# A decoder layer with routed experts: fill and step order changed, expert share applied before the scatter, last pass summed on TensorE and normalised on ScalarE

## Chip, cores and metric

One core of one Trainium2 chip runs the whole kernel as one program. The metric is device time in microseconds (us) of an execution, the median of the runs; lower is better.

## The reference, cut to what matters

The input x has 16 batch rows of 128 tokens, 256 wide. Three blocks follow each other, each with a residual and a LayerNorm:

```
x = layernorm(x + self_attn(x))            # per token: 16 heads attend to the 16 heads of the same token, RoPE
x = layernorm(x + cross_attn(x, ctx))      # 128 context rows per batch row, mask, its own layernorm on delta
scores = x @ router_w                      # 8 experts, top 2, the two weights renormalised
out_e  = (silu(x @ gate_e) * (x @ up_e)) @ down_e
x = layernorm(x + sum over the token's two experts of weight * out_e)
```

All matrix products are in float32. The sum of the last line is what the last pass of the kernel computes.

## The kernel before

A tile is the 128 tokens of one batch row (`P` = 128 partitions), so there are 16 tiles (`B`). The kernel is written for each engine by itself, with semaphores between them, and has four stages.

**Fill and steps.** The function `step(tP, tO, tQ, tB, tD, tE)`, written once for every engine, works on six tiles at once, each in another phase: projection (tP), layout of q and k through device memory (tO), self-attention (tQ), first LayerNorm and cross-attention scores (tB), cross-attention values and second LayerNorm (tD), routing (tE). Step j has tP = j+4 down to tE = j-1. Steps -4 to 1 are the fill and are written out; steps 2 to 11 are a hardware loop (`Fori`) on PE, DVE, ACT and POOL (SP: 2 to 10); the rest is the tail, written out. In a step, each engine runs its instructions in the written order, and the order around the change is this:

- SP issues nearly all DMAs. In a step: `x2_all` (L300), `x_in` of the next tile, which waits for `r1_done` (L304), four loads each of `q_heads` (L311) and `k_blk` (L316), then `da`, `ctxT_in`, `v_blk`, `attn` and `xT_in` (L340). Between steps -4 and -3 it issues twelve loads of weights, biases and first inputs (L345 to L350); between steps -2 and -1 the spare rows of `xs` (L356, 0.9 MB) and all expert weights (`wgu_sb`, 2 MB, and `wd_sb`, 1 MB).
- PE: `Y` = self-attention scores (L437), value products `U` (L417) of four head groups in the order 1, 0, 2, 3, other products between them, then `W` = q of the cross-attention (L545), the transposes of `ctxn` into `T` (L555), v (L563), the output projection `X` (L571 to L573), the cross-attention scores (L593, into T, Y, S2, S3).
- DVE: at the head of a step it clips the exponentials `ex` of groups 1 and 0 (L942), then row maxima `s_max` (L951), clip 2, subtraction, clip 3; at the end of a step it computes x2 (`x_pair`, L1059) after POOL's power (`rstd`, L872).
- ACT: exponentials, copies out of PSUM (all through L700), `q_pairs` (waits for `q_heads`), four `q_par` (L770), then `ctxnT`, then `vs` and its store.
- POOL: the powers of the LayerNorms (L872) and two indirect DMAs that write the tile's rows to their expert's region of `xs` (L890).

**Between.** DVE turns counts into a table of 39 slots (`SLOTS`) of 128 rows with their expert; SP and ACT clear the rest of each region (L284).

**Experts.** For each slot, SP fetches 128 rows of `xs` into one of six buffers `xg` (L384). A fetch of slot s waits for `xgT_done` and `to_done` of slot s-6: the rows' target index has then been copied out of column 256 of `xg` (`to`, L1155). PE works two slots ahead with the transposes (L652), then gate and up (L662), down (L680) and a transpose of `hid` (L672); DVE copies the result from PSUM (`yg`, L1169); POOL scatters it to `yd` (L922).

**Last pass.** Per tile, SP loads the two expert rows of each token (L395, two runs of 1 KB per token), DVE forms x2 + w0*y0 + w1*y1 (L1189, L1192), statistics (L1195 to L1199), POOL the power, DVE the normalised tile (L1206), SP stores it (L399). The weights w0, w1 come from one exponential over `gap_all` on ACT and three DVE operations in the expert stage.

Of the kernel before, what the change touches and what calls it, by code (L numbers as in the profile page):

```python
# [38 lines left out]
SPARE = E - 1  # L39
NB = 6  # L40
DW = D + 1


def decoder_layer(nc, x, xT, ctxT, mask, wqkv, wo, wq2, wk2, wv2, wo2, bq, bk, bv, bo, gamma,
                  beta, rscale, router, wgu, wd, out):
    es = ExitStack()
    with es:
# [9 lines left out]
        def sems(name, n):  # L57
# [100 lines left out]
        x2, x2_id = x2_pair[:, 0, 0:D], x2_pair[:, :, D:DW].bitcast(I32)  # L158
# [6 lines left out]
        gap_all = sb("gap_all", [P, B])  # L165
# [32 lines left out]
        ra = [sb(f"ra{i}", [P, D]) for i in range(2)]  # L198
        r3 = [sb(f"r3{i}", [P, D]) for i in range(2)]
# [13 lines left out]
        score_banks = (T, Y, S2, S3)  # L213
        xgT_banks, gu_banks, hT_banks, y_banks = (T, Y), (W, U), (X, K), (S2, S3)
# [12 lines left out]
        c_fill, c_ident, c_iota, c_ones, c_before, c_v1, c_vz, c_seen, c_spare, c_U = (  # L227
            sem("c_" + n) for n in ("fill", "ident", "iota", "ones", "before", "v1", "vz", "seen", "spare", "U"))
# [32 lines left out]
        ln3_step, pow3, o_done = (sem(n) for n in ("ln3_step", "pow3", "o_done"))  # L261
# [28 lines left out]
        def _(sp):  # L290
            sp.dma_start(xT_in[:], xT[0]).then_inc(xT_loaded, 16)
            sp.dma_start(wqkv_sb[:, :, 0:2 * D], wqkv[:, :, 0:2 * D]).then_inc(l_wqkv, 16)
            sp.dma_start(wqkv_sb[:, :, 2 * D:3 * D], wqkv[:, :, 2 * D:3 * D]).then_inc(l_wqkv, 16)
            for dst, src in ((bq_sb, bq), (bk_sb, bk), (bv_sb, bv), (mask_sb, mask)):
                sp.dma_start(dst[:], src).then_inc(l_cross, 16)

            def step(tP, tO, tQ, tB, tD, tE):
# [4 lines left out]
                if tB is not None and exists(tB + 1):  # L302
                    sp.wait_ge(r1_done, tB + 1)
                    sp.dma_start(x_in[:], one(x, tB + 1).rearrange("o p d -> (o p) d")).then_inc(x_loaded, 16)  # L304
                if tO is not None:
# [60 lines left out]

            sp.wait_ge(n_rest, 1)
# [6 lines left out]
            sp.wait_ge(spare_kept, 16)  # L374
# [892 lines left out]
```

## Time and profile before

| | |
|---|---|
| three runs | 475.0, 475.29 and 480.08 us, median 475.29 us |
| the profiled execution | 476.17 us, of which the span 474.3 us and 1.87 us around it |
| PE busy | 334.3 us (70% of the span) |
| DVE busy | 248.0 us (52%) |
| ACT busy | 183.9 us (39%) |
| POOL busy | 128.8 us (27%) |
| mean granted TensorE clock | 0.874 of full |

Busy time is an average over the four stages. They lie, by the first and last instructions of their kind, at about 0 to 345 us (fill, steps, tail), 345 to 359 us (table and clearing), 359 to 429 us (experts) and 429 to 469 us (last pass), so a change is read in the stage that it touches. The granted clock is given as a share of 2.4 GHz; 0.5 is 1.2 GHz.

### The profile page before, as it was taken

To read this page: it belongs to the slowest core of one execution; us is meant where nothing else is said; L and a number is where in the kernel's file an instruction comes from. 1 tells how busy PE (TensorE), PEld (TensorE's weight loads), DVE (VectorE), ACT (ScalarE), POOL (GpSimd) and SP (SyncE) were. 2 spreads that over 40 slices of the span, in tenths; PEclk is the share of its full clock that TensorE was granted. 3 is DMA by queue.
4 is the path that set the end of the run, shared out by engine and by line. 5 is a ranking of instruction groups with operands and counts; after the bars stand their busy time and mean duration, and the time that the engine had idled before them with its cause. 6 is when DMAs were issued, how large, how long until landed. Compare 5 with 4: busy or idle time off the path is not lost.

```text
span 474.3 us, 11072 instructions
## 1 busy us (share of the span) xinstructions
PE 334.3 (70%) x3287; PEld 260.9 (55%) x3287; DVE 248.0 (52%) x838; ACT 183.9 (39%) x458; POOL 128.8 (27%) x188
## 2 busy tenths in 40 slices
PE   4368197997988988988988987775516999990000
PEld 3356075765766766766765764643305888870000
DVE  5024054574575575575575575444421656563994
ACT  2032245544545545545545554333102555540000
POOL 6001001223223223223223223213210565562231
PEclk9778679999999999999999999879556999996555
DMA  2949825536436436436435534301053555533662
GB/s 89 229 86 290 182 73 100 96 97 131 82 101 129 82 101 136 77 98 135 84 93 133 93 80 86 68 11 35 33 111 90 155 167 159 163 109 122 182 188 73
DMA packets 144527, 53.95 MB, mean 114 GB/s; under 512 B 106896, under 2 KB 141072, under 8 KB 144240
## 3 DMA queue, kind: packets, MB, share of 16 engines
q1 hardware_dynamic: 129760, 37.43, 35.4%
q0 software_dynamic: 3408, 9.33, 5.8%
q10 hardware_dynamic: 11328, 6.82, 4.7%
q8 instruction: 15, 0.25, 0.2%
q14 instruction: 16, 0.13, 0.1%
HBM read 29.66 MB, written 21.78 MB: 108 GB/s over the span
## 4 chain that ended last, share of the span: by engine, by line
PE 33%; DVE 20%; issue 18%; DMA 9%; POOL 8%; SPq 5%; ACT 3%; DVEq 1%; POOLq 1%; ACTq 0%
DMA q_heads<-dqk 5%; PE U L662 4%; PE W L662 4%; PE W L457 3%; PE S L680 3%; PE K L480 3%; DVE ex L942 3%; POOL xs L890 3%; PE U L417 3%; PE K L483 2%; POOL rstd L872 2%; POOL rstdx L872 2%; ACT q_par L770 2%; DVE s_max L951 2%; SPq L311 2%
## 5 line engine op out<-in xcount | busy, mean ns | idle before, releaser
L872 POOL TENSOR_TENSOR rstd<-ve,neg_half 128x1 f32<-128x1 f32 x48 | 28.2, 588 | 174.9 <-DVE ve L978 142.5
L890 POOL DMA_INDIRECT xs<-x_pair,place x32 | 32.2, 1006 | 76.3 <-DVE place L1026 71.4
L922 POOL DMA_INDIRECT yd<-yg,to x39 | 37.4, 959 | 42.6 <-DVE to L1155 41.3
L424 PE MATMUL K<-xT_in,wqkv_sb 128*128 128x128 f32 x256 | 40.0, 304 | 8.4 <-DMA wqkv_sb<-wqkv_dram 6.1
L424 PEld LDWEIGHTS K<-xT_in,wqkv_sb 128*128 128x128 f32 x256 | 35.0, 210 | 14.0 <-issue 11.0
L417 PE MATMUL U<-ex,v 128*17 128x128 f32 x512 | 25.7, 288 | 22.9 <-DVE ex L942 22.9
L437 PE MATMUL Y<-k_blk,q_pairs 128*32 128x128 f32 x512 | 33.5, 414 | 7.8 <-ACT vs L700 7.0
L1031 DVE BATCH_NORM_STATS2 stx<-X 128x6 f32<-128x256 f32 x16 | 6.9, 432 | 59.7 <-PE X L573 59.7
L571 PE MATMUL X<-wo_sb,ctxnT 128*128 128x256 f32 x64 | 20.0, 439 | 17.1 <-ACT ctxnT L700 17.1
L417 PEld LDWEIGHTS U<-ex,v 128*17 128x17 f32 x512 | 9.6, 97 | 39.4 <-issue 30.1
L942 DVE TENSOR_SCALAR ex<-ex,ex_top 128x512 f32<-128x512 f32 x64 | 29.0, 479 | 3.4 <-issue 1.7
L700 ACT ACTIVATE q_pairs<-q_heads 128x512 f32<-128x512 f32 x16 | 17.6, 1101 | 30.8 <-DMA q_heads<-dqk 30.7
L437 PEld LDWEIGHTS Y<-k_blk,q_pairs 128*32 128x32 f32 x512 | 20.2, 127 | 15.5 <-ACT q_pairs L700 7.1
L593 PE MATMUL T<-q_par,kT 32*128 32x256 f32 x64 | 19.3, 423 | 10.5 <-ACT vs L700 10.5
L770 ACT ACTIVATE q_par<-W,bq_par,parity 128x128 f32<-128x128 f32 x64 | 24.0, 456 | 5.5 <-PE W L545 5.4
L571 PEld LDWEIGHTS X<-wo_sb,ctxnT 128*128 128x128 f32 x64 | 11.8, 206 | 24.1 <-ACT ctxnT L700 23.0
L712 ACT ACTIVATE ex<-Y 128x512 f32<-128x512 f32 x16 | 9.6, 597 | 38.0 <-PE Y L593 38.0
L680 PE MATMUL S<-wd_sb,hidT 128*128 x78 | 23.4, 381 | 0.9 <-ACT hidT L700 0.9
L700 ACT ACTIVATE attnT<-T 128x256 f32<-128x256 f32 x16 | 6.1, 384 | 42.8 <-PE T L449 42.8
L662 PE MATMUL W<-wgu_sb,xgT 128*128 x80 | 21.5, 392 | 0.0
L662 PE MATMUL U<-wgu_sb,xgT 128*128 x76 | 20.4, 393 | 0.0
L480 PE MATMUL K<-ctxT_in,wk_sb 128*128 128x128 f32 x128 | 19.8, 301 | 0.0
(181 smaller groups left out, 845.0 us busy)
## 6 DMA issues: line engine op xcount, KB each, us to landing
xg<-xs SPq DMA_DIRECT2D x39, 128.5 KB, 2.2
dqk<-qks ACTq DMA_DIRECT2D x16, 256.0 KB, 2.3
yy<-yd SPq DMA_DIRECT2D x16, 256.0 KB, 2.9
xT_in<-xT_dram SPq DMA_DIRECT2D x16, 128.0 KB, 2.1
dv<-vs ACTq DMA_DIRECT2D x16, 128.0 KB, 3.0
x_in<-x_dram SPq DMA_DIRECT2D x16, 128.0 KB, 2.1
ctxT_in<-ctxT_dram SPq DMA_DIRECT2D x16, 128.0 KB
q_heads<-dqk SPq DMA_DIRECT2D x64, 32.0 KB, 2.0
```

The costliest lines, as they stand in the source:

```text
L417: ins = nc.tensor.matmul(U[CW * i:CW * i + VW, P * r:P * r + P], v2[:, 8 * c + 2 * r + par], ex[:, r, c, par], start=True, stop=True, tile ...
L424: ins = nc.tensor.matmul(K[:, P * m:P * m + P], wqkv_sb[:, c, P * m:P * m + P], xT_in[:, c], start=(c == 0), stop=(c == KC - 1))
L437: ins = nc.tensor.matmul(Y[CW * g:CW * g + CW, P * n:P * n + P], q_pairs[:, s].rearrange("p a h -> p (a h)"), k_blk[:, :, :, 2 * s:2 * s + ...
L480: nc.tensor.matmul(K[:, P * m:P * m + P], wk2_sb[:, c, P * m:P * m + P], ctxT_in[:, c], start=(c == 0), stop=(c == KC - 1))
L571: nc.tensor.matmul(X[:, 0:D], ctxnT[:, c], wo2_sb[:, c], start=(c == 0), stop=False)
L662: ins = nc.tensor.matmul(gu_banks[b][:, 0:2 * F], xgT[b][:, c], wgu_sb[:, c, bass.ds(e, 1)].rearrange("p o f -> p (o f)"), start=(c == 0), ...
L680: nc.tensor.matmul(y_banks[b][:, 0:D], hidT[b][:], wd_sb[:, bass.ds(e, 1)].rearrange("p o d -> p (o d)"), start=True, stop=True).then_inc( ...
L770: nc.scalar.activation(q_par[:, c, a], W[:, P * c:P * c + P], ACT.Identity, scale=parity[:, a:a + 1], bias=bq_par[:, c, a:a + 1]).then_inc ...
L872: return nc.gpsimd.tensor_tensor(o, i, neg_half[:], ALU.pow)
L890: nc.gpsimd.indirect_dma_start(out=xs.rearrange("n p d -> (n p) d"), out_offset=bass.IndirectOffsetOnAxis(ap=place[:, k:k + 1], axis=0), i ...
L922: nc.gpsimd.indirect_dma_start(out=yd.rearrange("n p d -> (n p) d"), out_offset=bass.IndirectOffsetOnAxis(ap=to[b][:], axis=0), in_=yg[b][ ...
L942: nc.vector.tensor_scalar(e, e, EX_LO, top, ALU.max, ALU.min).then_inc(clipped[r], 1)
```

## The change

1. **Fill.** `wo`, `x_in`, `wk2`, `wv2`, `ctxT_in`, `wq2` and `wo2` are loaded before the first step instead of after it. The expert weights and the spare rows are no longer loaded in one piece each, but one expert per step at the end of steps 2 to 9 (`expert_weights`).
2. **Order in a step.** SP issues `x_in` after `q_heads` and `k_blk`. PE transposes `ctxn` before it computes q (`W`); ACT copies `ctxnT` before `q_pairs` and `q_par`. DVE's clips 1 and 0 for the next step's tile stand at the end of a step, ahead of the wait for POOL's power.
3. **Share column.** The weight of a row is computed in the step (gap on DVE right after the indices, exponential on ACT, three operations on POOL ahead of the indirect DMAs) and travels in a new column 257 of the row (`DW` = 258). DVE multiplies by it when it takes the expert's result out of PSUM. The buffer `xg` is therefore read until that point, and the fetch of slot s waits for `y_out` of slot s-6 in place of `to_done`.
4. **Last pass.** A row's index is now 2*token + k, so that a token's two rows lie side by side in `yd` (one run of 2 KB). PE adds x2 and the two rows with three products by the identity into one of four PSUM banks; DVE takes the statistics from PSUM and computes -mean*rstd; ACT normalises from PSUM and issues the store.

The diff, cut to its core:

```
         sp.dma_start(wqkv_sb[:, :, 2 * D:3 * D], wqkv[:, :, 2 * D:3 * D]).then_inc(l_wqkv, 16)
+        sp.dma_start(wo_sb[:], wo).then_inc(l_attw, 16)
...
+        for dst, src in ((wk2_sb, wk2), (wv2_sb, wv2)):
+            sp.dma_start(dst[:], src).then_inc(l_attw, 16)
...
+        def expert_weights(e):
+            sp.dma_start(wgu_sb[:, :, bass.ds(e, 1)], wgu[:, :, bass.ds(e, 1)]).then_inc(l_experts, 16)
+            sp.dma_start(wd_sb[:, bass.ds(e, 1)], wd[:, bass.ds(e, 1)]).then_inc(l_experts, 16)
+            sp.dma_start(one(xs, E * REGION + e).rearrange("n p d -> p n d"), blank[:, bass.ds(E + e, 1)]
+                         ).then_inc(spare_kept, 16)
...
-        sp.dma_start(wgu_sb[:], wgu).then_inc(l_experts, 16)
-        sp.dma_start(wd_sb[:], wd).then_inc(l_experts, 16)
...
+        with sp.Fori(FIRST, FIRST + E) as j:
+            step(j + 4, j + 3, j + 2, j + 1, j, j - 1)
+            expert_weights(j - FIRST)
...
             if s >= NB:
                 sp.wait_ge(xgT_done, s - NB + 1)
-                sp.wait_ge(to_done, s - NB + 1)
+                sp.wait_ge(y_out, s - NB + 1)
...
+            pe.wait_ge(y_out, SLOTS)
+            pe.wait_ge(x2_kept, 16 * B)
+            for t in range(B):
+                b, n = t % NF, t % NB
+                pe.wait_ge(xg_loaded[n], 16 * (len(range(n, SLOTS, NB)) + t // NB) + 16)
+                if t >= NF:
+                    pe.wait_ge(o_done, t - NF + 1)
+                nc.tensor.matmul(sum_banks[b][:, 0:D], ident[:], x2_all[:, t], start=True, stop=False)
+                for k in range(TOP):
+                    ins = nc.tensor.matmul(sum_banks[b][:, 0:D], ident[:], yy[n][:, k], start=False,
+                                           stop=(k == TOP - 1))
+                ins.then_inc(sum_done, 1)
...
+                act.wait_ge(off_done, t + 1)
+                if t >= NB:
+                    act.wait_ge(stored[n], 16 * (t // NB))
+                nc.scalar.activation(o_sb[n][:], sum_banks[t % NF][:, 0:D], ACT.Identity, scale=rstd3[b][:],
+                                     bias=off3[b][:]).then_inc(o_done, 1)
+                act.wait_ge(o_done, t + 1)
+                act.dma_start(out[t], o_sb[n][:]).then_inc(stored[n], 16)
...
+                    nc.gpsimd.tensor_scalar(den[:], second[:], 1.0, 2.0, ALU.add, ALU.mult).then_inc(w_step, 1)
...
+                    nc.gpsimd.tensor_tensor(x2_pair[:, 0, D + 1:DW], den[:], neg_one[:], ALU.pow).then_inc(w_step, 1)
...
+                    nc.gpsimd.tensor_tensor(x2_pair[:, 1, D + 1:DW], x2_pair[:, 0, D + 1:DW], second[:], ALU.mult
+                                            ).then_inc(w_done, 1)
...
-                nc.vector.tensor_copy(yg[s % NB][:], y_banks[b][:, 0:D]).then_inc(y_out, 1)
+                nc.vector.tensor_scalar(yg[s % NB][:], y_banks[b][:, 0:D], xg[s % NB][:, D + 1:DW], None, ALU.mult
+                                        ).then_inc(y_out, 1)
...
+            def stats(t):
+                b = t % 2
+                dve.wait_ge(sum_done, t + 1)
+                nc.vector.bn_stats(st3[b][:], sum_banks[t % NF][:, 0:D]).then_inc(ln3_step, 1)
...
+            def shift(t):
+                b = t % 2
+                dve.wait_ge(pow3, t + 1)
...
+                nc.vector.tensor_scalar(off3[b][:], mv3[b][:, 0:1], rstd3[b][:], -1.0, ALU.mult, ALU.mult
+                                        ).then_inc(off_done, 1)
```

How the instructions stand, at three places (in brackets the semaphores that an instruction waits for; ISA and REGISTER rows are waits and register work without a tile).

SP, from the end of step -2 into step -1, before:

```order
L337 DMA attn<-da 128x256 [waits a_kept]
L340 DMA xT_in<-xT_dram 128x256 [waits qk_done]
L356 DMA xs<-blank 128x7x257 [waits c_spare]
L358 DMA wgu_sb<-wgu_dram 128x4096
L359 DMA wd_sb<-wd_dram 128x2048
L304 DMA x_in<-x_dram 128x256 [waits r1_done]
L311 DMA q_heads<-dqk 16x16x32 [waits q_paired,qk_kept]
L311 DMA q_heads<-dqk 16x16x32 x3
```

and SP at the same place now:

```order
L346 DMA attn<-da 128x256 [waits a_kept]
L349 DMA xT_in<-xT_dram 128x256 [waits qk_done]
L317 DMA q_heads<-dqk 16x16x32 [waits q_paired,qk_kept]
L317 DMA q_heads<-dqk 16x16x32 x3
L322 DMA k_blk<-dqk 16x16x32 [waits sc_done]
L322 DMA k_blk<-dqk 16x16x32 x3
L326 DMA x_in<-x_dram 128x256 [waits r1_done]
L329 DMA da<-o_n 128x16x16 [waits on_done]
```

The three large DMAs are gone from here, and `x_in` with its wait stands behind the eight layout loads.

DVE, from the end of the looped step into the first step written out behind the loop, before (`ve` is the variance plus epsilon, `x_pair` is x2, `ex` the clips):

```order
L1048 BN_AGGR mv<-st 128x2 [waits st2_done,c_float]
L1049 ISA
L1052 TENSOR_SCALAR ve<-mv 128x1 [waits pow2,ln2_step]
L1056 REGISTER_ALU [waits x2T_done,pow2]
L1059 TENSOR_SCALAR x_pair<-r,mv,rstd 128x256 [waits sorted_x0,x2_paired,x2_kept]
L1120 REGISTER_ALU
L1120 COMPARE_AND_BRANCH
L942 TENSOR_SCALAR ex<-ex,ex_top 128x512 [waits exp_done1]
L942 TENSOR_SCALAR ex<-ex,ex_top 128x512 [waits exp_done0]
L951 TENSOR_REDUCE s_max<-Y 128x16 [waits sc_done]
L942 TENSOR_SCALAR ex<-ex,ex_top 128x512 [waits exp_done2]
```

and DVE at the same place now:

```order
L1084 BN_AGGR mv<-st 128x2 [waits st2_done,c_float]
L1085 ISA
L1088 TENSOR_SCALAR ve<-mv 128x1 [waits pow2,ln2_step]
L978 ISA [waits exp_done1]
L978 TENSOR_SCALAR ex<-ex,ex_top 128x512
L978 TENSOR_SCALAR ex<-ex,ex_top 128x512 [waits exp_done0]
L1095 REGISTER_ALU [waits x2T_done,pow2]
L1098 TENSOR_SCALAR x_pair<-r,mv,rstd 128x256 [waits sorted_x0,x2_paired,x2_kept]
L1159 REGISTER_ALU
L1159 COMPARE_AND_BRANCH
L985 TENSOR_REDUCE s_max<-Y 128x16 [waits sc_done]
L978 TENSOR_SCALAR ex<-ex,ex_top 128x512 [waits exp_done2]
```

Clips 1 and 0 have moved from behind x2 and the branch to the place between `ve` and x2.

ACT, in the second half of the looped step, before (`x1T`, `ctxnT`, `vs` are copies out of PSUM):

```order
L700 ACTIVATE x1T<-T 128x256 [waits q2_done,x1T_done]
L762 REGISTER_ALU
L700 ACTIVATE q_pairs<-q_heads 128x512 [waits sc_done,q_loaded]
L770 ACTIVATE q_par<-W,bq_par,parity 128x128 [waits q2_done]
L770 ACTIVATE q_par<-W,bq_par,parity 128x128 x3
L700 ACTIVATE ctxnT<-T 128x256 [waits wo2_done,ctxnT_done]
L780 REGISTER_ALU
L782 REGISTER_ALU [waits v_done]
L700 ACTIVATE vs<-Y 128x256 [waits v_kept]
```

and ACT there now:

```order
L774 ACTIVATE second<-gap 128x1 [waits w_done,gap_done]
L714 ACTIVATE x1T<-T 128x256 [waits q2_done,x1T_done]
L714 ACTIVATE ctxnT<-T 128x256 [waits wo2_done,ctxnT_done]
L786 REGISTER_ALU
L714 ACTIVATE q_pairs<-q_heads 128x512 [waits sc_done,q_loaded]
L794 ACTIVATE q_par<-W,bq_par,parity 128x128 [waits q2_done]
L794 ACTIVATE q_par<-W,bq_par,parity 128x128 x3
L801 REGISTER_ALU [waits v_done]
L714 ACTIVATE vs<-Y 128x256 [waits v_kept]
```

`ctxnT` has moved ahead of five operations, and `second`, the exponential of the gap, is new.

## Rows read from the trace of the kernel before

**Rows 1.** Busy time by stretch (loop, experts, last pass): length, engines, PEclk, DMA share, GB/s

```profile
120.00:279.00 159.00, 140.47 (x1654) 107.94 (x1651) 94.71 (x308) 83.21 (x190) 41.08 (x63) 1.00 0.47 103
359.00:429.00 70.00, 66.72 (x351) 56.87 (x351) 38.66 (x159) 34.43 (x117) 36.73 (x39) 0.96 0.48 143
441.00:463.00 22.00, 0.00 (x0) 0.00 (x0) 20.54 (x63) 0.00 (x0) 6.61 (x10) 0.50 0.63 185
```

**Rows 2.** Timeline of the fill: start us, us, what, idle before and releaser

```profile
55.99 1.07 ACT L700 ACTIVATE q_pairs<-q_heads 128x512 f32<-128x512 f32 x1 [10.21 <-DMA q_heads<-dqk]
...
58.87 0.76 PE L593 MATMUL T<-q_par,kT 32*128 32x256 f32 x1 [10.52 <-ACT vs L700]
...
77.70 0.48 PE L593 MATMUL T<-q_par,kT 32*128 32x256 f32 x1
```

**Rows 3.** The chain that ended last, in the fill: start us, us, what

```profile
18.69 4.45 DMA q_heads<-dqk
...
43.30 12.66 DMA q_heads<-dqk
```

**Rows 4.** Timeline of one step of the loop (step 8)

```profile
214.12 0.42 DVE L1013 TENSOR_TENSOR ctxn<-U,c_rec 128x256 f32<-128x256 f32 x1
...
214.20 1.11 ACT L700 ACTIVATE q_pairs<-q_heads 128x512 f32<-128x512 f32 x1 [0.30 <-DMA q_heads<-dqk]
...
215.58 1.50 ACT L770 ACTIVATE q_par<-W,bq_par,parity 128x128 f32<-128x128 f32 x4 [0.27 <-PE W L545]
215.98 1.04 POOL L890 DMA_INDIRECT xs<-x_pair,place  x1 [4.27 <-DVE place L1026]
...
216.96 0.39 ACT L700 ACTIVATE ctxnT<-T 128x256 f32<-128x256 f32 x1
...
217.41 1.13 PE L571 MATMUL X<-wo_sb,ctxnT 128*128 128x256 f32 x4 [0.78 <-ACT ctxnT L700]
...
218.70 0.48 PE L593 MATMUL T<-q_par,kT 32*128 32x256 f32 x1
...
222.82 0.41 DVE L1059 TENSOR_SCALAR x_pair<-r,mv,rstd 128x256 f32<-128x256 f32 x1 [0.85 <-POOL rstd L872]
...
223.42 0.88 DVE L942 TENSOR_SCALAR ex<-ex,ex_top 128x512 f32<-128x512 f32 x2 [0.18 <-issue]
224.05 0.72 PE L417 MATMUL U<-ex,v 128*17 128x128 f32 x16 [1.01 <-DVE ex L942]
```

**Rows 5.** Timeline of the tail: PE's value products of the last tile

```profile
329.64 1.11 PE L417 MATMUL U<-ex,v 128*17 128x128 f32 x24 [3.65 <-DVE ex L942]
```

**Rows 6.** Timeline of the expert stage, about one slot in its middle

```profile
380.21 0.42 DVE L1169 COPY yg<-S 128x256 f32<-128x256 f32 x1
...
380.54 0.14 DVE L1155 COPY to<-xg 128x1 int32<-128x1 int32 x1
...
381.34 0.38 PE L652 MATMUL Y<-ident,xg 128*128 128x128 f32 x2
...
381.67 0.34 SPq L384 DMA_DIRECT2D xg<-xs  x1
...
381.83 0.42 DVE L1169 COPY yg<-S 128x256 f32<-128x256 f32 x1
```

**Rows 7.** The line of the fetches: time from issue to landing

```profile
DMA to landing us min/median/max: 2.0/2.2/3.3
```

**Rows 8.** The chain in the expert stage, two gate-and-up groups at its start

```profile
361.23 1.71 PE W L662 x4
...
365.47 0.87 PE W L662 x4
```

**Rows 9.** Timeline of the last pass: first sum, stores of the last tiles, last statistics

```profile
434.17 0.48 DVE L1189 SCALAR_TENSOR_TENSOR ra<-yy,w_all,x_all 128x256 f32<-128x256 f32 x1 [6.21 <-DMA yy<-yd]
...
463.57 5.44 SPq L399 DMA_DIRECT2D out_dram<-o_sb  x4
...
466.61 0.43 DVE L1195 BATCH_NORM_STATS2 st<-r 128x6 f32<-128x256 f32 x1
```

More of the change, by code:

```diff
@@ L225, in decoder_layer @@
         stored = sems("stored", NB)
-        c_fill, c_ident, c_iota, c_ones, c_before, c_v1, c_vz, c_seen, c_spare, c_U = (
-            sem("c_" + n) for n in ("fill", "ident", "iota", "ones", "before", "v1", "vz", "seen", "spare", "U"))
+        c_fill, c_ident, c_iota, c_ones, c_before, c_seen, c_spare, c_U = (
+            sem("c_" + n) for n in ("fill", "ident", "iota", "ones", "before", "seen", "spare", "U"))
         c_idents, c_ids, c_block, c_parity, c_masks, c_vones = (sem("c_" + n) for n in (
@@ L317, in step @@
                                      ).then_inc(k_loaded, 16)
+                if tB is not None and exists(tB + 1):
+                    sp.wait_ge(r1_done, tB + 1)
+                    sp.dma_start(x_in[:], one(x, tB + 1).rearrange("o p d -> (o p) d")).then_inc(x_loaded, 16)
                 if tQ is not None:
@@ L556, in step @@
                     ins.then_inc(ctxnT_done, 1)
+                if tB is not None:
+                    pe.wait_ge(x1T_out, tB + 1)
+                    pe.wait_ge(r1_done, tB + 1)
+                    for m in range(KC):
+                        for c in range(KC):
+                            ins = nc.tensor.matmul(W[:, P * m:P * m + P], wq2_sb[:, c, P * m:P * m + P],
+                                                   x1T[:, c], start=(c == 0), stop=(c == KC - 1))
+                    ins.then_inc(q2_done, 1)
                 if tP is not None:
@@ L755, in step @@
                     copy(v2[:, :, 0:HD], K[:, D:2 * D].rearrange("p (h d) -> p h d", d=HD)).then_inc(v2_out, 1)
+                if tE is not None:
+                    act.wait_ge(gap_done, tE + 1)
+                    if after(tE, 1):
+                        act.wait_ge(w_done, tE)
+                    nc.scalar.activation(second[:], gap[:], ACT.Exp).then_inc(second_done, 1)
                 if tB is not None:
@@ L760, in step @@
                     copy(flat(x1T[:]), T[:, 0:D]).then_inc(x1T_out, 1)
+                if tD is not None:
+                    act.wait_ge(ctxnT_done, tD + 1)
+                    if after(tD, 1):
+                        act.wait_ge(wo2_done, tD)
+                    copy(flat(ctxnT[:]), T[:, 0:D]).then_inc(ctxnT_out, 1)
                 if tO is not None:
@@ L772, in step @@
                                                  bias=bq_par[:, c, a:a + 1]).then_inc(q_out, 1)
-                if tD is not None:
-                    act.wait_ge(ctxnT_done, tD + 1)
-                    if after(tD, 1):
-                        act.wait_ge(wo2_done, tD)
-                    copy(flat(ctxnT[:]), T[:, 0:D]).then_inc(ctxnT_out, 1)
                 if tP is not None:
@@ L808, in _ @@
                 clear_rest(act, e)
-            act.wait_ge(gap_done, B)
-            nc.scalar.activation(second[:], gap_all[:], ACT.Exp).then_inc(second_done, 1)
             def slot_x(s):
@@ L991, in step @@
                     nc.vector.max_index(r_idx[:], r_top[:], S3[:, 0:E]).then_inc(indexed, 1)
+                    if after(tE, 1):
+                        dve.wait_ge(second_done, tE)
+                    nc.vector.tensor_scalar(gap[:], r_top[:, 1:2], r_top[:, 0:1], None,
+                                            ALU.subtract).then_inc(gap_done, 1)
                     dve.wait_ge(indexed, tE + 1)
@@ L1052, in step @@
                     nc.vector.tensor_scalar(ve2[:], mv2[:, 1:2], EPS, None, ALU.add).then_inc(ln2_step, 1)
+                clip(1, tB)
+                clip(0, tB)
+                if tD is not None:
                     dve.wait_ge(pow2, tD + 1)
@@ L1113, in _ @@
             dve.wait_ge(c_scaled, 3)
-            dve.wait_ge(c_top, 2)
             step(*tiles(0))
```

192 lines of the change are left out of this document (77 added, 115 removed).

## Prediction

> **What bounds the kernel now.** I read the busy time by stretch first. In the loop PE is busy 140.47 of 159 us at a granted clock of 1.00, in the expert stage 66.72 of 70 us at 0.96, in the last pass not at all: there DVE is busy 20.54 of 22 us [rows 1]. So PE bounds the first two stages and DVE the last, and each has to be judged by what makes that engine wait.
>
> Second, the fill, by its timeline and the chain. PE stands still for 10.52 us before the cross-attention scores of tile 0, because ACT stood 10.21 us for `q_heads` [rows 2]; in the chain this load takes 12.66 us, and an earlier one 4.45 us [rows 3]. In front of the long one SP had queued 4 MB of expert weights and spare rows.
>
> Third, one step of the loop. From the scores of tile 1 at 77.70 [rows 2] to those of step 8 at 218.70 [rows 4] there are eight steps, 17.6 us each. In a step PE waits 1.01 us for DVE's clips and 0.78 us for ACT's `ctxnT` [rows 4]. In the tail the same wait for a clip is 3.65 us [rows 5]. The 12% of the loop in which PE is not busy leave at most about 2.0 us a step.
>
> Fourth, the expert stage: two `yg` copies start 1.62 us apart, one slot [rows 6], and nothing in it waits for a fetch.
>
> **The change part by part**, against the profiled execution (476.17 us, 0.9 above the median).
>
> *Fill.* Before the first `q_heads` SP issues seven loads fewer, at about 0.34 each [rows 6], 2.4 us; behind a shorter queue the load should land in the 2.0 to 3.3 us of a fetch [rows 7] and not in 4.45, another 1.2 to 2.4. I take 4.2 (bounds 2 and 5). The second `q_heads` has no 4 MB in front and no `x_in` with its wait: ACT's 10.21 us go, less what is late next. That is q itself, which PE finishes shortly after ACT is free, so I take 9.5 (bounds 7 and 10.2). The step from 58.87 to 77.70 is 18.8 us; with PE no longer idle before it, I expect it to become a step of the loop's new length below, 16.4: 2.4 less. Fill together: -16.1.
>
> *Order in a step.* Clips 1 and 0 cost 0.88 us and stand between x2 and the maxima; DVE waits 0.85 us for POOL just ahead of x2 [rows 4], and there they stand now. So maxima, clip 2 and the products behind them come 0.88 earlier, and the 1.01 us wait of PE goes. With `ctxnT` first, PE's output projection no longer waits 0.78. But the scores behind it need `q_par` and `vs`, which come later on ACT: `ctxn` ends at 214.54, its transposes take about 0.4 (0.38 for a pair, rows 6), then `ctxnT` 0.39, `q_pairs` 1.11, `q_par` 1.50, `vs` another 0.4 as `ctxnT` [rows 4]: 218.34 against 218.70 before. So 0.36 of the 0.78 is left for the scores; the rest reaches DVE's LayerNorm and keeps the clips inside the wait. Step: 0.88 + 0.36 = 1.25 less, 16.4 us. For the eleven steps between step 0 and step 11: -13.8. Bounds: 0.36 alone gives -4.0; PE without any wait gives 2.0 a step, -22.
>
> *Tail.* In the last three steps PE waits, so the whole chain counts: clip 1 no longer follows POOL's power and x2 (the 0.85 and 0.41 of rows 4) but precedes them, and `ctxnT` no longer follows four `q_par` (1.50). By rows 5 at most 3.65 a step can go at this wait. I take 2 a step, -6 (bounds -2 and -9).
>
> *Share column.* One 128x1 operation on DVE moves into the chain before `ctxn`; the nearest row is the 0.14 of `to` [rows 6], of which some 0.1 is spent before `ctxn` in each step; it is inside the rounding above. POOL's three small operations stand in its 4.27 us wait for `place` [rows 4]; if that cover were gone they would delay the scatter, which nothing in the step waits for. At the end, once: +0.2.
>
> *Expert weights in the loop.* 0.5 MB a step, at a DMA share of 0.47 in the loop [rows 1]. SP has them issued before x2 is ready. I cost them at nothing; the bound is a rival below.
>
> *Expert stage.* Here the change adds a wait. In rows 6 the transposes at 381.34 are those of slot 13 and the copy that ends at 382.25 is that of slot 9. Its buffer is wanted by slot 15, whose transposes would start two slots later, at 384.58. SP needs 0.99 us from the end of `to` (380.68) to the issue that it released (381.67) [rows 6], a fetch lands after 2.2 [rows 7]: 382.25 + 0.99 + 2.2 = 385.44, 0.86 too late. Queued behind the late fetch on PE are gate and up of the next slot, then everything. It repeats: the transposes of slot 12 began at 379.72, so three slots take (382.25 - 379.72) + 0.99 + 2.2 + 0.05 = 5.77 us, 1.92 a slot against 1.62. For the 32 slots from 6 to 38 this is 9.6, with the first delay +10. Bounds by the landing times of rows 7: 2.0 gives 1.86 a slot, +8; 3.3 gives 2.29, +21. I stay near the median. The product that replaces the copy has the same shape and source, 0.42 [rows 6].
>
> *Last pass.* PE does three 128x256 products a tile. Four groups of gate and up are two such products: 1.71 us at the start of the expert stage, 0.87 later [rows 8]; a tile costs 2.57 or 1.31. The clock stood at 0.50 while PE was idle [rows 1], and the expert stage took some 6 us until the low rows end; so I count 6 us at the lower level (1.2 GHz; 2.3 tiles) and 13.7 tiles at 1.31, 17.9 us. Sums end 24 us after the first, at 458.1 if the first starts at 434.17 [rows 9]. From the last statistics (466.61) to the last issued store (469.01) it is 2.4 us [rows 9], and the new shift adds 0.2: 460.7 instead of 469.0, -8. Beside a tile of 1.31, ACT has its copy (0.39) and a store to issue (0.34), DVE the statistics and two tiny operations, about 1.1. DMA moves 384 KB a tile; at 0.63 share for 185 GB/s [rows 1] it could carry 294 GB/s, 1.31 a tile, and longer runs should help: it just keeps up. Bounds: PE at 2.4 GHz from the start, -11; at 1.2 GHz throughout, +9.
>
> Sum: -16.1 - 13.8 - 6 + 0.2 + 10 - 8 = -33.7, so 442.5 for an execution like the profiled one, 441.5 at the median; I say 441.
>
> **Rivals.**
>
> *The fetch is hidden anyway.* The 0.86 us could be found if SP released faster than the 0.99 seen. Against it: the 0.99 and 2.2 are plain rows. Without the +10: 431.
>
> *PE stays at 1.2 GHz in the last pass.* For it: PE is idle for over 6 us before [rows 9] and works in bursts of three products between waits for loads. Against it: six loads are issued ahead, so PE has no gap until well after 6 us. All tiles at 2.57 would add 17.2: 458. The Trainium skill, TensorE: Matmul & The Clock Gate, section "HAM oscillation — how this bites in real kernels", says that bursts of matmuls shorter than the transfer waits between them find the engine at half rate again each time; by that rule, were each tile such a burst, the result would be this rival's. The trace agrees in kind: rows 8 show the low level after an idle stretch, and the 0.96 of the expert stage that a dense one leaves it.
>
> *The steps do not shrink.* The pieces of expert weights lie on SP's queue ahead of the next `q_heads`. 4 MB held it 12.66 us [rows 3] instead of 2.0 [rows 7]; an eighth is 1.33 a step, 10.7 over eight steps: 452. For it: in the loop ACT already waits 0.30 for `q_heads` [rows 4]. Against it: `q_heads` no longer waits behind `x_in`, and `q_pairs` now stands behind `ctxnT`, both of which give it time. The Trainium skill, DMA: Bandwidth & Descriptors, section "Queues, rings and completion order", has each engine take a queue's descriptors in ring order; the 12.66 agrees. By that rule the pieces delay what follows on SP's queue by the 1.33, and whether it shows depends on this slack.
>
> *The other side: the expert stage falls to 1.2 GHz.* The new wait, 0.30 in each 1.92 us, could cost PE its clock. The slot is nearly all PE work, so at the lower level it takes about twice 1.62: 39 slots add 63 in place of the 10: 494, slower than before. It turns the sign once some 27 slots run low. Against it: the loop keeps 1.00 at a busy share of 0.88 [rows 1], and 1.62 of 1.92 is 0.84.
>
> **How the numbers follow.** The forecast 0.70; fetch hidden 0.08; last pass low 0.06; steps not shrinking 0.13; expert stage low 0.03. The forecast's own spread from the bounds is about 10 to either side; 430 takes in the hidden fetch, 456 the steps that do not shrink. A measurement of this kernel tells about 1% from no change. All cases but the last are faster by more, and I keep a little for what I have not seen: faster 0.94, same 0.03, slower 0.03.
>
> **What would show it.** In the changed profile: ACT's wait for `q_heads` in the fill under 2 us, first scores near 45; steps of 16.4; PE's 1.01 and 0.78 gone, with a short wait of the scores for `vs`; slots 1.9 apart with PE waiting for `xg`; sums 2.6 apart for 6 us, then 1.3. It is wrong if slots stay at 1.62, if steps stay at 17.6, or if the sums stay at 2.6.

## The result and the profile after

The changed kernel takes 439.69 us (median of four runs, 438.29 to 440.82) against 477.69 us before (four runs, 475.0 to 480.84): ratio 0.920, 95% interval 0.912 to 0.928. The forecast was 441 with a range of 430 to 456, so the total fits; three of its terms, the steps, the tail and the experts, don't, and their errors cancel. The table takes each stretch of the two profiled executions between the same marks, read in their timelines (spans 474.3 and 438.0).

| stretch | before | after | change | predicted |
|---|---|---|---|---|
| start to the scores of tile 1 | 77.70 | 62.68 | -15.0 | -16.1 |
| eleven steps, to the scores of tile 12 | 193.84 | 176.98 | -16.9 | -13.8 |
| tail, to the first fetch of the experts | 85.76 | 75.63 | -10.1 | -6 (+0.2 for the share) |
| first fetch to first product | 10.5 | 9.8 | -0.7 | |
| experts, first to last product (38 slots) | 59.7 | 75.3 | +15.6 | +10 |
| last product to last store | 41.2 | 32.6 | -8.6 | -8 |
| last store to the end | 5.6 | 5.0 | -0.6 | |

The marks of the eleven steps, of the experts and of the last store, before and after (the lines with a count give ns min/median/max and the first and last start):

```profile
271.54 0.48 PE L593 MATMUL T<-q_par,kT 32*128 32x256 f32 x1
239.66 0.48 PE L595 MATMUL T<-q_par,kT 32*128 32x256 f32 x1 [0.27 <-ACT vs L714]
L1169 DVE COPY yg<-S x39: 417/417/425, 367.8 to 427.5; 128x256 f32<-128x256 f32 x39
L1208 DVE TENSOR_SCALAR yg<-S,xg x39: 477/477/486, 325.1 to 400.4; 128x256 f32<-128x256 f32 x39
L399 SPq DMA_DIRECT2D out_dram<-o_sb x16: 332/350/356, 438.2 to 468.7; - x16
L866 ACTq DMA_DIRECT2D out_dram<-o_sb x16: 338/338/354, 413.9 to 433.0; - x16
```

Busy time by stretch (loop, experts, most of the last pass; columns as in [rows 1]):

```profile
100.00:239.00 139.00, 131.15 (x1572) 108.01 (x1572) 89.60 (x295) 80.21 (x192) 48.94 (x87) 1.00 0.65 143
337.00:400.00 63.00, 55.71 (x274) 40.72 (x273) 32.15 (x123) 27.31 (x91) 29.61 (x31) 1.00 0.44 125
412.00:432.00 20.00, 18.36 (x86) 15.81 (x84) 13.71 (x61) 8.46 (x15) 8.22 (x15) 1.00 0.68 211
```

PE is busier in the loop (94% against 88), less busy in the experts (88% against 95, [rows 1]), and its granted clock is 1.00 in all three. The fill, in its timeline, where [rows 2] showed 10.21 and 10.52 us of waiting:

```profile
42.60 1.09 ACT L714 ACTIVATE q_pairs<-q_heads 128x512 f32<-128x512 f32 x1
46.03 0.45 PE L595 MATMUL T<-q_par,kT 32*128 32x256 f32 x1 [1.09 <-ACT vs L714]
62.68 0.45 PE L595 MATMUL T<-q_par,kT 32*128 32x256 f32 x1 [0.57 <-ACT vs L714]
```

ACT no longer waits for `q_heads`, and q itself, as forecast, is what comes next. A step of the loop, in its timeline (to set beside [rows 4]):

```profile
191.24 0.43 DVE L1067 BATCH_NORM_STATS2 stx<-X 128x6 f32<-128x256 f32 x1 [2.74 <-PE X L575]
191.47 0.48 PE L595 MATMUL T<-q_par,kT 32*128 32x256 f32 x1 [0.27 <-ACT vs L714]
...
194.28 0.15 DVE L1088 TENSOR_SCALAR ve<-mv 128x1 f32<-128x1 f32 x1
194.41 0.88 DVE L978 TENSOR_SCALAR ex<-ex,ex_top 128x512 f32<-128x512 f32 x2
...
195.47 0.77 PE L419 MATMUL U<-ex,v 128*17 128x128 f32 x16
195.56 0.41 DVE L1098 TENSOR_SCALAR x_pair<-r,mv,rstd 128x256 f32<-128x256 f32 x1 [0.27 <-POOL rstd L900]
196.06 0.69 DVE L985 TENSOR_REDUCE s_max<-Y 128x16 f32<-128x512 f32 x1
...
197.20 0.41 PE L419 MATMUL U<-ex,v 128*17 128x128 f32 x8 [0.59 <-DVE ex L978]
...
203.49 0.42 DVE L1051 TENSOR_TENSOR ctxn<-U,c_rec 128x256 f32<-128x256 f32 x1
...
207.30 0.43 DVE L1067 BATCH_NORM_STATS2 stx<-X 128x6 f32<-128x256 f32 x1 [2.74 <-PE X L575]
207.53 0.48 PE L595 MATMUL T<-q_par,kT 32*128 32x256 f32 x1 [0.27 <-ACT vs L714]
```

A step is 16.06 us. PE's waits of 1.01 and 0.78 are gone and the short one for `vs` is there; the wait for clip 2, 0.21 before, is 0.59 now, which was not forecast. In the tail, PE's value products wait 2.12 us where it was 3.65 [rows 5]:

```profile
288.42 0.84 PE L419 MATMUL U<-ex,v 128*17 128x128 f32 x16 [2.12 <-DVE ex L978]
```

The expert stage, slots 17 to 20 (transposes of slots 17 and 20, the product of slot 14, the fetch of slot 20), and the landing times of all fetches (to set beside [rows 6, 7]):

```profile
352.03 0.44 PE L654 MATMUL Y<-ident,xg 128*128 128x128 f32 x2 [0.56 <-DMA xg<-xs]
...
354.23 0.48 DVE L1208 TENSOR_SCALAR yg<-S,xg 128x256 f32<-128x256 f32 x1
...
355.51 0.34 SPq L391 DMA_DIRECT2D xg<-xs  x1
...
357.94 0.44 PE L654 MATMUL T<-ident,xg 128*128 128x128 f32 x2 [0.38 <-DMA xg<-xs]
...
DMA to landing us min/median/max: 2.0/2.3/3.8
```

This is the ring of the forecast: 2.68 from the transposes to the end of the product, 0.80 to the issue, 2.43 to the next transposes, 5.91 us for three slots. The last pass, first sums (to set beside [rows 9]):

```profile
407.11 1.19 PE L704 MATMUL T<-x_all,ident 128*128 128x256 f32 x2 [6.70 <-DMA yy<-yd]
...
409.80 1.06 PE L704 MATMUL Y<-x_all,ident 128*128 128x256 f32 x2
...
412.07 0.59 PE L704 MATMUL W<-x_all,ident 128*128 128x256 f32 x2
...
413.36 0.59 PE L704 MATMUL U<-x_all,ident 128*128 128x256 f32 x2
```

The first two sums are 2.7 and 2.3 us apart, all others 1.29.

### The profile page after: what moved, and what is told of

Its sections match the earlier page's. It is cut to its first block, busy times and chain, and to the rows that moved or that the text cites. A ratio compares the mean times of both kernels' runs of the same rounds, so it can differ in the third digit from the quotient of the medians.

```text
span 438.0 us, 11435 instructions
## 1 busy us (share of the span) xinstructions
PE 351.6 (80%) x3383; PEld 278.4 (64%) x3383; DVE 230.8 (53%) x803; ACT 195.7 (45%) x489; POOL 145.8 (33%) x237
## 4 chain that ended last, share of the span: by engine, by line
PE 36%; issue 19%; DVE 13%; DMA 12%; POOL 9%; SPq 5%; ACT 3%; DVEq 1%; POOLq 0%; ACTq 0%
DMA xg<-xs 6%; PE W L459 4%; PE K L482 4%; POOL xs L926 4%; PE K L485 3%; PE U L419 3%; POOL rstd L900 2%; PE U L664 2%; PE W L664 2%; PE K L426 2%; PE Y L439 2%; DVE ex L978 2%; POOL rstdx L900 2%; DMA dqk<-qks 2%; PE S L495 2%
## 5 line engine op out<-in xcount | busy, mean ns | idle before, releaser
L900 POOL TENSOR_TENSOR rstd<-ve,neg_half 128x1 f32<-128x1 f32 x48 | 30.0, 624 | 143.3 <-DVE ve L1012 117.8
L426 PE MATMUL K<-xT_in,wqkv_sb 128*128 128x128 f32 x256 | 38.1, 294 | 8.8 <-DMA wqkv_sb<-wqkv_dram 6.7
L426 PEld LDWEIGHTS K<-xT_in,wqkv_sb 128*128 128x128 f32 x256 | 33.0, 200 | 13.8 <-issue 10.9
L419 PEld LDWEIGHTS U<-ex,v 128*17 128x17 f32 x512 | 13.9, 101 | 21.3 <-DVE ex L978 12.5
L682 PE MATMUL S<-wd_sb,hidT 128*128 x78 | 25.1, 404 | 1.5 <-ACT hidT L714 0.9
L595 PE MATMUL T<-q_par,kT 32*128 32x256 f32 x64 | 17.8, 397 | 6.9 <-ACT vs L714 4.9
L1208 DVE TENSOR_SCALAR yg<-S,xg 128x256 f32<-128x256 f32 x39 | 18.7, 478 | 1.2 <-PE S L682 1.1
L459 PE MATMUL W<-wo_sb,attnT 128*128 128x256 f32 x64 | 18.7, 417 | 0.5 <-ACT attnT L714 0.5
L654 PE MATMUL T<-ident,xg 128*128 128x128 f32 x40 | 8.6, 298 | 13.1 <-DMA xg<-xs 13.1
L482 PE MATMUL K<-ctxT_in,wk_sb 128*128 128x128 f32 x128 | 18.9, 292 | 0.0
L682 PEld LDWEIGHTS S<-wd_sb,hidT 128*128 128x128 f32 x78 | 12.4, 188 | 9.8 <-issue 9.0
```

The costliest lines, as they stand in the source:

```text
L419: ins = nc.tensor.matmul(U[CW * i:CW * i + VW, P * r:P * r + P], v2[:, 8 * c + 2 * r + par], ex[:, r, c, par], start=True, stop=True, tile ...
L426: ins = nc.tensor.matmul(K[:, P * m:P * m + P], wqkv_sb[:, c, P * m:P * m + P], xT_in[:, c], start=(c == 0), stop=(c == KC - 1))
L459: ins = nc.tensor.matmul(W[:, 0:D], attnT[:, c], wo_sb[:, c], start=(c == 0), stop=(c == KC - 1))
L482: nc.tensor.matmul(K[:, P * m:P * m + P], wk2_sb[:, c, P * m:P * m + P], ctxT_in[:, c], start=(c == 0), stop=(c == KC - 1))
L682: nc.tensor.matmul(y_banks[b][:, 0:D], hidT[b][:], wd_sb[:, bass.ds(e, 1)].rearrange("p o d -> p (o d)"), start=True, stop=True).then_inc( ...
L900: return nc.gpsimd.tensor_tensor(o, i, neg_half[:], ALU.pow)
```

## The experiments

Times are medians, with the ratio to runs of the kernel before on the same chip and its 95% interval.

### The held buffer

**The hold taken out of the changed kernel.**

```diff
-                    sp.wait_ge(y_out, s - NB + 1)
+                    sp.wait_ge(to_done, 2 * (s - NB + 1))
...
                 nc.vector.tensor_copy(to[s % NB][:], xg[s % NB][:, D:D + 1].bitcast(I32)).then_inc(to_done, 1)
+                nc.vector.tensor_copy(sh[s % NB][:], xg[s % NB][:, D + 1:DW]).then_inc(to_done, 1)
...
-                nc.vector.tensor_scalar(yg[s % NB][:], y_banks[b][:, 0:D], xg[s % NB][:, D + 1:DW], None, ALU.mult
+                nc.vector.tensor_scalar(yg[s % NB][:], y_banks[b][:, 0:D], sh[s % NB][:], None, ALU.mult
```

> The changed kernel, with the share copied out of column 257 next to the target index, so that a fetch waits for that copy (as before the change for the index) and no longer for the product of slot s-6. Theory (the held buffer sets the slot): slots fall from 2.0 us back to about 1.62, the stretch from the first to the last product falls from 75.3 to about 60 us, and the time falls by 13 to 15 us to about 425. Rival (slots are longer because the fetches themselves land later with the longer row, or because the product is dearer than the copy): slots stay near 2.0 and the time near 440.

Measured: 425.46 us (0.889, 0.884 to 0.893). The products, by their tile (count, ns min/median/max, first and last start):

```profile
L1211 DVE TENSOR_SCALAR yg<-S,sh x39: 476/477/484, 328.1 to 388.5; 128x256 f32<-128x256 f32 x39
```

From the first to the last it is 60.4 us, against 75.3 with the hold and 59.7 before the change. The row is still 258 wide and the product still 0.48 long, so neither is what the slots paid for.

**The hold put into the kernel before.**

```diff
-                    sp.wait_ge(to_done, s - NB + 1)
+                    sp.wait_ge(y_out, s - NB + 1)
```

> The kernel before with one line changed: the fetch of slot s waits for the copy out of PSUM of slot s-6 in place of the index copy. Rows stay 257 wide and nothing is multiplied. Theory of the held buffer: slots go from 1.62 to about 2.0 us, the expert stage from 60 to 73 to 76 us, the time from 477 to about 490 to 493. Rival (longer rows or the product): no change, 475 to 478.

Measured: 493.41 us (1.031, 1.027 to 1.035), 15.2 above the kernel before in the same call.

```profile
L1169 DVE COPY yg<-S x39: 414/416/426, 372.7 to 448.7; 128x256 f32<-128x256 f32 x39
```

The stretch is 76.0 us: one line, without a share or a longer row, gives the whole loss.

**Eight buffers in place of six, the hold kept** (`xg` alone; `NB` stays 6 for the rest).

```diff
-                b = s % NB
-                if s >= NB:
-                    sp.wait_ge(xgT_done, s - NB + 1)
-                    sp.wait_ge(y_out, s - NB + 1)
+                b = s % NX
+                if s >= NX:
+                    sp.wait_ge(xgT_done, s - NX + 1)
+                    sp.wait_ge(y_out, s - NX + 1)
```

> The changed kernel with eight buffers for the fetched rows in place of six, the wait for the product kept. Theory of the held buffer: a fetch may start two slots (3.2 us) sooner, more than the 0.86 that it was late and than the late landings (3.8 against 2.3), so slots fall to about 1.62 and the time to about 425. If the work on DVE or POOL per slot had become the bound, more buffers would change nothing: 440.

Measured: 426.33 us (0.893, 0.887 to 0.898), first to last product 60.3. The hold costs only through the distance of six slots. The rival in which the fetch is hidden anyway is out, and so is that of a falling clock: with the hold the clock stays at 1.00.

### The parts of the step and the fill, one at a time in the kernel before

**The fill alone** (the diff of part 1 of the change).

> The kernel before with the change of the fill alone (seven loads ahead of the first step, expert weights and spare rows one expert per step in steps 2 to 9); x_in still ahead of q_heads. Theory (the two waits for q_heads in the fill go): the first scores come at 46 to 48 us in place of 58.9, the steps of the loop stay at 17.6 to 17.8, the time falls by 11 to 14 us to 464 to 467. Rival of the prediction (the pieces on SP's queue delay the next q_heads by 1.33 us in each of eight steps): the eight steps become about 18.9 us long, the time stays near 475.

Measured: 462.39 us (0.974, 0.967 to 0.981), 13.8 less, a little better than expected. First scores at 47.2, steps of 17.7 against 17.6 before, and not the 18.9 of the rival.

**The expert weights in one piece again, in the changed kernel.**

```diff
-            for j in range(-2, FIRST):
+            step(*tiles(-2))
+            sp.wait_ge(c_spare, 1)
+            sp.dma_start(xs[E * REGION:].rearrange("n p d -> p n d"), blank[:, E:]).then_inc(spare_kept, 16)
+            sp.dma_start(wgu_sb[:], wgu).then_inc(l_experts, 16)
+            sp.dma_start(wd_sb[:], wd).then_inc(l_experts, 16)
+            for j in range(-1, FIRST):
...
-                expert_weights(j - FIRST)
```

> The changed kernel with all expert weights and spare rows in one piece between steps -2 and -1 again, the rest of the fill as changed. Theory (4 MB ahead of it on SP's queue is what held the second q_heads): the first scores come 8 to 10 us later, at 54 to 57 us, the steps stay at 16.1, the time is 447 to 450. Rival (x_in and its wait, or the late weights, were the cause): first scores near 46 to 48, time 438 to 441; if the pieces in the loop cost anything, steps get shorter than 16.1.

Measured: 451.14 us (0.950, 0.944 to 0.955), 11.5 above the changed kernel's median and a little beyond what was expected. Its timeline:

```profile
54.49 1.07 ACT L717 ACTIVATE q_pairs<-q_heads 128x512 f32<-128x512 f32 x1 [11.78 <-DMA q_heads<-dqk]
...
57.37 0.76 PE L598 MATMUL T<-q_par,kT 32*128 32x256 f32 x1 [12.43 <-ACT vs L717]
```

With 4 MB issued ahead of it, ACT waits 11.78 us for this load, although the seven other loads are early. That agrees with the rule of the Trainium skill, DMA: Bandwidth & Descriptors, section "Queues, rings and completion order", that each engine takes a queue's descriptors in ring order. Steps are 16.09 us with the pieces in the loop and 16.08 without them: there they cost nothing, and the rival of the steps that do not shrink is out.

**The clips alone.**

```diff
-                clip(1)
-                clip(0)
...
+                clip(1, tB)
+                clip(0, tB)
+                if tD is not None:
                     dve.wait_ge(pow2, tD + 1)
```

> The kernel before with the clips of groups 1 and 0 moved to the end of the step ahead, and nothing else. Prediction: 0.88 us a step. Theory after the result (a wait of PE costs its idle time and the overlap of back-to-back products that it breaks, 1.01 + 0.34 = 1.35 us; a new wait for clip 2 gives some 0.4 back): steps of 16.5 to 16.8 us. In the tail, where the chain counts, 1 to 2 us a step. Time 460 to 466.

Measured: 466.81 us (0.982, 0.976 to 0.988), 9.4 less; steps of 17.02, so 0.60 a step and not 0.8 to 1.1, and the last three scores together only 1.0 us closer. The time and the steps miss what was expected.

```profile
213.52 0.43 DVE L1029 BATCH_NORM_STATS2 stx<-X 128x6 f32<-128x256 f32 x1 [3.47 <-PE X L573]
...
216.56 0.16 DVE L1050 TENSOR_SCALAR ve<-mv 128x1 f32<-128x1 f32 x1
...
217.84 0.41 DVE L1060 TENSOR_SCALAR x_pair<-r,mv,rstd 128x256 f32<-128x256 f32 x1 [0.27 <-POOL rstd L872]
218.34 0.69 DVE L949 TENSOR_REDUCE s_max<-Y 128x16 f32<-128x512 f32 x1
219.48 0.41 PE L417 MATMUL U<-ex,v 128*17 128x128 f32 x8 [1.00 <-DVE ex L942]
```

PE's 1.01 before the first value products is gone and stands again, as 1.00, before those of clip 2. What did shrink is a wait of DVE: 0.27 for the power, where it was 0.85 [rows 4].

**The order of `ctxn` alone** (PE: transposes ahead of `W`; ACT: `ctxnT` ahead of `q_pairs`, as in part 2 of the change).

> The kernel before with the order of ctxn alone: PE transposes ctxn before q, ACT copies ctxnT before q_pairs and q_par. Prediction: 0.36 us a step, and more in the tail (up to 1.5 a step, as ctxnT no longer follows q_par). Theory after the result: 0.65 us a step. Steps of 17.0 to 17.3, the last three scores 3 to 5 us closer together, time 464 to 472. Rival (the scores still end on q_par and vs, so that nothing is gained): steps of 17.6, time 473 to 478.

Measured: 457.43 us (0.962, 0.956 to 0.968), 18.8 less, well beyond what was expected: steps of 16.63 and the last three scores together 6.6 us closer.

```profile
205.34 0.42 DVE L1013 TENSOR_TENSOR ctxn<-U,c_rec 128x256 f32<-128x256 f32 x1
...
207.86 1.03 PE L571 MATMUL X<-wo_sb,ctxnT 128*128 128x256 f32 x4
...
209.15 0.43 DVE L1031 BATCH_NORM_STATS2 stx<-X 128x6 f32<-128x256 f32 x1 [2.58 <-PE X L573]
...
212.15 0.15 DVE L1052 TENSOR_SCALAR ve<-mv 128x1 f32<-128x1 f32 x1
...
214.55 0.68 DVE L951 TENSOR_REDUCE s_max<-Y 128x16 f32<-128x512 f32 x1
...
222.07 0.42 DVE L1013 TENSOR_TENSOR ctxn<-U,c_rec 128x256 f32<-128x256 f32 x1
```

Both misses have one reason. DVE's own order closes a ring: it starts `ctxn`, waits for PE, ACT and PE to bring `X` (`stx`), waits for POOL's power, takes the row maxima `s_max`, and works on to the next `ctxn`. Cut at the starts of `ctxn`, `stx`, `ve` (the input of that power) and `s_max`, one step is:

| from, to | before | clips | ctxn | changed |
|---|---|---|---|---|
| `ctxn`, `stx` | 4.69 | 4.70 | 3.81 | 3.81 |
| `stx`, `ve` | 3.00 | 3.04 | 3.00 | 3.04 |
| `ve`, `s_max` | 2.41 | 1.78 | 2.40 | 1.78 |
| `s_max`, next `ctxn` | 7.50 | 7.52 | 7.52 | 7.43 |
| step | 17.60 | 17.04 | 16.73 | 16.06 |

Each edit shortens one piece, 0.63 by the clips and 0.88 by `ctxn`, and leaves the others as they were.

**Clip 2 ahead of the row maxima** tells whether PE or this ring sets the step: it takes PE's new wait away and leaves DVE the same work.

```diff
+                clip(2, tD)
                 if tQ is not None:
                     dve.wait_ge(sc_done, tQ + 1)
                     nc.vector.tensor_reduce(s_max[:], sv, AX, ALU.max).then_inc(s_maxed, 1)
-                clip(2, tD)
```

> Share copied out, and in the step DVE clips group 2 ahead of the row maxima instead of behind them. In the changed kernel PE waits 0.59 us a step for this clip. Theory (that wait is on PE's chain): the steps go from 16.08 to about 15.5 to 15.7 us, 5 to 7 us over the loop, time 418 to 421. Rival (row maxima then come later and PE waits for what follows from them, the transposed probabilities or the LayerNorm behind them): steps stay at 16.0 to 16.1, time 424 to 426.

Measured: 425.61 us (0.897, 0.893 to 0.901); steps of 16.08, as without the edit.

```profile
190.84 0.43 DVE L1068 BATCH_NORM_STATS2 stx<-X 128x6 f32<-128x256 f32 x1 [2.74 <-PE X L576]
...
196.30 0.41 PE L420 MATMUL U<-ex,v 128*17 128x128 f32 x8
...
206.96 0.43 DVE L1068 BATCH_NORM_STATS2 stx<-X 128x6 f32<-128x256 f32 x1 [2.74 <-PE X L576]
```

PE's wait of 0.59 is gone, and from `stx` to `stx` it is 16.1 as before. In this loop PE is busy 94% of the time, and it is still not the engine whose order sets the period.

### The last pass

**The last pass of before in the changed kernel** (DVE adds the rows, which carry their shares already, and normalises; SP stores).

> The changed kernel with the last pass as it was before the change: DVE adds x2 and the two rows (already multiplied by their shares), normalises, and SP stores; a token's rows still side by side. Prediction's term (8 us, DVE's 2.13 us a tile against PE's 1.31 after some 6 us at the lower clock): tiles 2.1 us apart, the stretch from the last product of the experts to the last store 41 us in place of 32.6, the time 447 to 449. Rival (the rows side by side, one run of 2 KB, gave the gain): stretch under 37 us, 440 to 443.

Measured: 445.56 us (0.941, 0.936 to 0.947), 39.1 us from the last product to the last store: between the two expectations.

```profile
409.27 0.42 DVE L1205 SCALAR_TENSOR_TENSOR ra<-yy,x_all 128x256 f32<-128x256 f32 x1
...
411.25 0.42 DVE L1205 SCALAR_TENSOR_TENSOR ra<-yy,x_all 128x256 f32<-128x256 f32 x1
```

Tiles are 1.98 to 2.00 us apart where they were 2.10 to 2.13: without a weight per partition each of the two additions takes 0.42 in place of 0.48 [rows 9]. So of the 8.6 us about 2.1 (41.2 to 39.1) are not owed to PE and ACT, and 6.5 (39.1 to 32.6) are.

**PE kept busy in two idle stretches**, by products that nobody reads.

```diff
             ins.then_inc(n_rowed, 1)
+            for i in range(13):
+                nc.tensor.matmul(K[:, 0:D], ident[:], wq2_sb[:, 0], start=True, stop=True)
             pe.wait_ge(n_slots, 1)
...
+            for i in range(14):
+                nc.tensor.matmul(K[:, 0:D], ident[:], wq2_sb[:, 0], start=True, stop=True)
             pe.wait_ge(y_out, SLOTS)
```

> The changed kernel with idle time of PE filled by products that nobody reads: 13 before the first transposes of the expert stage, 14 between the last product of the experts and the first sum of the last pass. Theory (PE's low clock after idling costs twice, some 2.5 us at the start of the experts and 2.6 us at the start of the last pass): sums are 1.3 us apart from the first one on, the last pass ends 2 to 3 us sooner; at the experts' start the first result comes about 2.5 us sooner, of which the wait for the fetches keeps a part. Together 435 to 437. Rival (the last pass waits for its loads): the sums get gaps before them and the last pass ends at the same time; 438 to 440.

Measured: 440.57 us (0.922, 0.918 to 0.926): no gain that this shows. In the trace the last pass does become shorter, 30.2 us in place of 32.6, with sums 1.3 to 1.4 us apart from the first one on:

```profile
408.69 0.67 PE L709 MATMUL T<-x_all,ident 128*128 128x256 f32 x2 [0.60 <-DMA yy<-yd]
410.06 0.59 PE L709 MATMUL Y<-x_all,ident 128*128 128x256 f32 x2
411.35 0.59 PE L709 MATMUL W<-x_all,ident 128*128 128x256 f32 x2
```

The experts keep nothing: their first product comes 0.8 us sooner after the first fetch (9.0 against 9.8), and the stretch to the last one, which the fetches set, is 0.7 longer (76.0 against 75.3). Against the gain of the pass stands that this execution made its first fetch 1.8 us later (317.1 against 315.3), 1.1 of which it was late already ahead of the added products.

> The two best parts together: share copied out, and PE kept busy ahead of the experts and of the last pass by products that nobody reads. Theory: the last pass gives 2.4 us as in the run with the warm engine alone, and at the experts' start the 0.8 us that the fetches took back there stay: 422 to 423.5 against 425.5. Rival (what the warm engine saves is lost to the loads of the last pass or is noise): 425 to 426.

Measured: 422.24 us (0.892, 0.888 to 0.897).

> All three: share copied out, clip of group 2 first, PE kept busy in the two idle stretches. If both theories hold the gains add: 415 to 419.

Measured: 422.41 us (0.891, 0.887 to 0.894), and not 415 to 419, as the clip gave nothing. Beside the kernel that has the copied share and the clip edit without the added products (425.61, same chip), the difference is 3.2 us by the medians and 3.0 by the stretch after the last product (33.3 against 30.3). The intervals of the ratios overlap, so the trace carries this and the times only agree with it. The share copied out with the warm engine has the lowest median here, 0.028 of the time before, some 13 us, under the changed kernel by the ratios (0.892 against 0.920). It is not shown to be faster than the share copied out alone, whose ratio, measured on another chip, is 0.889.

## Why the prediction was right, and where it was not

That the total came within 2 us of the forecast owes something to luck: the experts cost 5.6 us more than forecast, the steps and the tail gave some 7 more than forecast.

**Fill**: right in cause and in its sum, -15.0 for -16.1, but not in how that is split. The wait of 10.21 us was that of the 4 MB, shown by putting them back. With them back the first scores come at 57.37, 1.5 us before the old 58.87: the seven loads gave about 1.5, where the forecast took 4.2 with 2 as its least. SP did issue its last load 2.3 us sooner, at 14.89, but the first `q_heads` went out at 16.76 in place of 17.31, as it needs the stored q and k, which landed only at 16.67. The 4 MB gave 11.3 in this execution for 9.5 forecast; kernels with the same fill have their first scores anywhere from 46.0 to 48.3 us, so 9 to 11.

**Order in a step**: the sum was near (-16.9 for -13.8), its working was wrong. The step that failed is "So PE bounds the first two stages", as far as it concerns the loop, with the clips priced by PE's wait for them and `ctxnT` by the scores. The clips gave 0.60 and not 0.88: they fill DVE's wait for the power, of which 0.27 stays. `ctxnT` gave 0.9 to 1.0 and not 0.36: the forecast saw that the output projection comes 0.78 sooner and held that only the part which reaches the scores counts; but DVE's statistics wait for that projection, and the whole of it is in DVE's ring.

**Tail**: mis-sized, -10.1 for -6, beyond the bound of -9. The last three scores come 7.8 us closer together; `ctxn` alone gives 6.6, or 2.2 a step where the forecast had 1.50 for it, and the clips alone 1.0. Another 1.7 lie behind the steps, from the last indices (346.18 and 305.87 us) to the first fetch (357.3 and 315.3), where the forecast priced no gain. Every kernel here that was built on the changed one has this stretch at 9.0 to 10.3 us, every one built on the kernel before at 11.1 to 11.7, so the fill, the clips or the order of `ctxn` alone do not bring it; what does stays open.

**Experts**: the mechanism was right, and the term mis-sized, +15.6 for +10. A round of three slots was worked out as 5.77. A plain round is 5.91: the product takes 0.48 where a copy took 0.42, SP 0.80 and not 0.99, the landing 2.43 and not 2.25. But rounds are not alike: between the transposes of slots 14 and 35 (346.24 and 388.85 us) there are seven, of 5.79 to 6.79 us, 6.09 in the mean. From the issue to the transposes they take 2.51 in the mean where the forecast had 2.25, and the rest of a round 3.57 for 3.52, so the landing is the part that was too cheap: 3.3 us for slot 23, in the longest of the seven. These rounds cost 8.5 us. The products of slots 0 to 11 take 6.0 us longer than before, with a landing of 3.8 for slot 14 at their end, and the last slots 1.1. The forecast named the late landings as a bound (3.3, +21) and stayed at the median. A late landing delays all that stands behind it on PE, so the median of all fetches was too low a price; whether an early one gives anything back, no run shows.

**Last pass**: right, -8.6 for -8, low clock for the first tiles included. The rival that it stays at 1.2 GHz is out: the granted clock is 1.00 from 412 us on. The Trainium skill, TensorE: Matmul & The Clock Gate, section "HAM oscillation — how this bites in real kernels", tells of bursts shorter than the waits for their loads, each of which starts at half rate again. The trace shows the lower level for the first two tiles only, as PE has no wait for loads after them.

## What to carry to other kernels

In a software-pipelined loop, find the ring before pricing a wait: cut one period into pieces, start to start, on the engine whose waits are all answers to its own earlier work, and ask which piece an edit shortens; a busier engine beside it may wait less and the period stay. When a buffer is read longer, work out the round (last read, release, issue, landing) over the number of buffers, and price the landing by its spread, since a tight ring adds up the late ones. A small value that is needed late can be copied out of a buffer in place of holding it: here 0.14 us of DVE a slot bought back 14 us.

## What the runs showed of the hardware that was not expected

- PE's clock fell again after a wait of 1.97 us. In the run with the share copied out and the engine kept busy, it rises while the 13 products run; PE then waits 1.97 us for the first fetch, and the first gate and up run at 1.2 GHz once more (windows; PEclk is the third figure from the end):

```profile
306.80:314.20 7.40, 7.33 (x28) 5.87 (x26) 0.41 (x1) 0.00 (x0) 0.96 (x1) 0.79 0.49 164
314.20:317.50 3.30, 0.82 (x4) 0.61 (x5) 0.22 (x2) 0.38 (x1) 0.00 (x0) 0.88 0.37 97
317.50:319.60 2.10, 2.10 (x8) 1.64 (x7) 0.00 (x0) 0.46 (x2) 0.00 (x0) 0.50 0.45 115
```

  A wait of 0.60 us ahead of the last pass did not do that.
- Two DVE operations were dearer with a scalar per partition: the copy of 128x256 out of PSUM takes 0.42 us, its product with a column 0.48; the addition of two 128x256 tiles takes 0.42 with an immediate factor, 0.48 with a column of weights. The normalisation out of SBUF, with two columns, takes 0.41 all the same.
- ACT's records overlap: `q_pairs` is shown as 1.08 us, and the next operation starts 0.99 after it. The forecast added such durations up: 3.80 us from the end of `ctxn` to the scores, where it took 3.62.
